# Windowed attention over cached pages on one core: values copied and spread by transfers, keys turned by quarters, prologue reordered

### Which function is being tuned?

```python
x = x + einsum('bct,bcd->bdt', x, L0_weights[cond])
q, k, v = x @ Wq.T, x @ Wk.T, x @ Wv.T                 # 8, 4 and 4 heads of 32
q, k = rope(rms(q), pos), rope(rms(k), pos)            # pos = kv_lens + t
k_blocks = k_blocks.at[blk, :, off, :].set(k)          # new rows go into the cache pages
v_blocks = v_blocks.at[blk, :, off, :].set(v)
scores = einsum('bghtd,bgsd->bghts', q, k_all) * SCALE # 128 keys back, masked by position
o = einsum('bghts,bgsd->bghtd', softmax(scores), v_all)
out = x + o @ Wo.T
```

### What was edited?

Values are no longer turned. `lay_v` copies a gathered value page set on DVE in another order (offset, group, channel), and SP then spreads it by eight transfers for each group of pages from 11 partitions onto 88, so that keys stand on the partitions as `attend` wants them. `turn_v` (PE) and `keep_v` (ACT) are gone. A key half is now 11 slots times 8 offsets, and the constants of the mask, the view of the keys in `score` and the order in `attend` follow. Key pages are turned in four quarters, one in each stage, and `project_o` is cut into two halves, one in each stage. The gather of cached value pages stands behind the mask of its tile, and the key gathers keep their place. `score` waits for `p_kept` inside, before its last matmuls, where `stage` had that wait behind `score`.

In the prologue, the row indices are made before the matches of the eight older slots, the first six rows go out between the last weight tiles, two of the three base gathers stand behind the first eight rows, the key chunks are squared and rooted at other steps, the reading back of values waits for the second page set of the keys, and values are laid back after four rotations of the queries in place of six. The output store on SP is interleaved with the spreading.

```diff
-        KEY_STEPS = ((9, 18), (19, 25), (26, 30), (31, None))
+        KEY_STEPS = ((9, 12), (17, 20), (25, 28), (29, None))
-        Q_FIRST = 5
+        Q_FIRST = 3
...
+            def spread(g, p):
+                sp.wait_ge(v_laid, 2 * g + 2)
+                if not isinstance(g, int) or g >= 2:
+                    sp.wait_ge(summed_o, 4 * g - 4)
                 for b2 in range(2):
+                    for rg in range(TPS):
+                        first = T * rg + PADDED * b2
+                        to = 1024 * b2 + 2 * P * rg
+                        sp.dma_start(VR[p][0:CH, to:to + 2 * P], V_LAID[p][first:first + SLOTS, :]).then_inc(v_spread[p][b2], 16)
...
+                for p in range(2):
+                    spread(2 * i + p, p)
+                    store(4 * i + 2 * p - 3, 1)
+                    store(4 * i + 2 * p - 2, 0)
...
+                if q == 5:
+                    pool.wait_ge(row_set, 1)
+                    pool.wait_ge(rows_filled, 16)
+                    put_rows(0, 3)
                 if q == 6:
-                    get_base(ORDER[1])
-                    get_base(ORDER[2])
...
+                    put_rows(3, 6)
+            put_rows(6, 8)
+            get_base(0)
+            get_base(1)
+            put_rows(8, NT)
...
-                cols = slice(BW // 2 * half, BW // 2 * (half + 1))
-                dve.transpose(turned[p][:, cols].rearrange("p (g k o) -> p g o k", g=G // 2, o=BLOCK),
+                cols = slice(BW // 4 * half, BW // 4 * (half + 1))
+                dve.transpose(turned[p][:, cols].rearrange("p (g k o) -> p g o k", g=G // 2, o=OFFS),
                               buf[p][:, cols].rearrange("p (g o d) -> p g o d", g=G // 2, d=HD)).then_inc(done, 1)
+            def lay_v(g, p, half):
+                dve.wait_ge(v_in[p], 16 * (g - p) + 32)
...
+                dve.tensor_copy(V_LAID[p].rearrange("p (o c g d) -> p c o g d", o=OFFS, c=2, d=HD)[:, half, :, :, :],
+                               VG[p].rearrange("p (g o d) -> p o g d", g=G, d=HD)[:, OFFS * half:OFFS * (half + 1), :, :]).then_inc(v_laid, 1)
...
+                        turn(KG, KT, k_in, kt_set, g + 1, 1 - p, 2 * b2 + c_)
...
+                    if not loop and 1 <= n <= 2:
+                        lay_v(n - 1, n - 1, c_)
+                    elif b2 == 1 and (loop or n + 1 < NT):
+                        lay_v(g + 1, 1 - p, c_)
...
-                    keep_v(j, m)
...
-            def turn_v(m):
...
+                    if m % 2 == 0:
+                        pe.wait_ge(v_spread[1 - m // 4][m // 2 % 2], 64 * (i + m // 4))
                     attend((m - 4) % 8)
...
-                if m % 2 == 0 and (loop or 6 <= j):
-                    project_o(n - 3, 1 - m // 2 % 2)
+                if loop or 6 <= j:
+                    project_o(n - 3, 1 - m // 2 % 2, m % 2)
```

More of the change, by code:

```diff
@@ L56 @@
 CH = KEYS // 2
+OFFS = BLOCK // 2
 NW = WR * B
@@ L193, in build @@
         COVER_B = ARENA[:, 1792:1792 + WR * BLOCK // 2].bitcast(BF16)
-        SAME = [region(2048 + NW * i, NW) for i in range(2)]
-        SAME_W = [region(2816 + NW * i, NW) for i in range(2)]
+        SAME = [region(23040 + NW * i, NW) for i in range(2)]
+        SAME_W = [region(23808 + NW * i, NW) for i in range(2)]
         LHS = [sb(f"lhs{i}", P)[:, :] for i in range(2)]
@@ L209, in build @@
         QT = [region(24576 + D * i, D) for i in range(2)]
-        VR = [region(25088 + 1024 * i, 1024) for i in range(2)]
+        VR = [region(6144, BW), region(25088, BW)]
         ON = [region(27136 + D * i, D) for i in range(2)]
@@ L258, in build @@
         v_in = [sem(f"v_in{i}") for i in range(2)]
[L259 to L262, removed]
+        kt_set, v_laid, q_scaled, qt_set, lower_set, mask_set, repeat_set = (sem(n) for n in (
+            "kt_set", "v_laid", "q_scaled", "qt_set", "lower_set", "mask_set", "repeat_set"))
+        scored, lowest, probs, p_turned, p_kept = (sem(n) for n in (
+            "scored", "lowest", "probs", "p_turned", "p_kept"))
+        v_spread = [[sem(f"v_spread{i}{b2}") for b2 in range(2)] for i in range(2)]
         inverted, summed_o, divided, at_set, y_done, y_set = (sem(n) for n in (
@@ L343, in _, with store @@
             out_tiles = out.rearrange("(j s) c t -> j (s c) t", s=TPS)
-            with sp.Fori(0, NG) as g:
+            def spread(g, p):
+                sp.wait_ge(v_laid, 2 * g + 2)
+                if not isinstance(g, int) or g >= 2:
+                    sp.wait_ge(summed_o, 4 * g - 4)
                 for b2 in range(2):
-                    sp.wait_ge(y_set, 2 * g + b2 + 1)
-                    sp.dma_start(out_tiles[bass.ds(2 * g + b2, 1)].rearrange("o p t -> p (o t)"),
-                                 Y[b2]).then_inc(y_sent[b2], 16)
+                    for rg in range(TPS):
+                        first = T * rg + PADDED * b2
+                        to = 1024 * b2 + 2 * P * rg
+                        sp.dma_start(VR[p][0:CH, to:to + 2 * P], V_LAID[p][first:first + SLOTS, :]).then_inc(v_spread[p][b2], 16)
+            def store(n, b2):
+                sp.wait_ge(y_set, n + 1)
+                sp.dma_start(out_tiles[bass.ds(n, 1)].rearrange("o p t -> p (o t)"), Y[b2]).then_inc(y_sent[b2], 16)
+            spread(0, 0)
+            spread(1, 1)
+            store(0, 0)
+            with sp.Fori(1, NG // 2) as i:
+                for p in range(2):
+                    spread(2 * i + p, p)
+                    store(4 * i + 2 * p - 3, 1)
+                    store(4 * i + 2 * p - 2, 0)
+            for n in range(NT - 3, NT):
+                store(n, n % 2)
             for b2 in range(2):
@@ L386, in get_base, with put_rows @@
                                             bounds_check=CACHE - 1, oob_is_err=False).then_inc(base_in[j], 16)
-            def put_rows(n):
-                pool.wait_ge(k_scaled, n + 1)
-                for j in range(*KEY_CHUNKS[n]):
+            def put_rows(a, b):
+                for j in range(a, b):
+                    for n in range(KC):
+                        if j == KEY_CHUNKS[n][0]:
+                            pool.wait_ge(k_scaled, n + 1)
                     pool.indirect_dma_start(new_rows, bass.IndirectOffsetOnAxis(row_idx[:, j:j + 1], 0), ROW[:, j, :], None,
@@ L465, in _ @@
             gather_new(1, VG, v_in, upd[1])
-            def asked(n):
-                return n // 2 + 2, (keys, values)[n % 2]
             for n in range(NT - 2):
[L473 to L483, removed]
+                g = n // 2 + 2
+                if n % 2 == 0 and g < NG:
+                    pool.wait_ge(kt_set, 2 * n + 4)
+                    gather_cache(g, *keys[:3])
+                if n % 2 == 1 and g < NG:
+                    gather_new(g, KG, k_in, upd[0])
                 pool.wait_ge(qt_set, n + 1)
@@ L488, in _ @@
                 mask(n + 2)
+                if n % 2 == 0 and g < NG:
+                    pool.wait_ge(v_laid, n + 2)
+                    gather_cache(g, *values[:3])
+                if n % 2 == 1 and g < NG:
+                    gather_new(g, VG, v_in, upd[1])
         @block.vector
@@ L588, in _ @@
                 dve.tensor_tensor(*part, ALU.mult).then_inc(tables_q, 1)
[L591 to L597, removed]
@@ L600, in _ @@
[L600 to L605, removed]
@@ L606, in _ @@
[L606 to L621, removed]
@@ L652, in rope_keys @@
                 dve.wait_ge(k_scaled, n + 1)
+            dve.wait_ge(tables_k, 4)
+            dve.wait_ge(tables_q, 4)
             rope_keys(0)
+            per_off = [P, WR, BLOCK]
+            dve.wait_ge(over_ps, 1)
+            dve.tensor_tensor(row_of.rearrange("p (j o) -> p j o", o=BLOCK), c("off").unsqueeze(1).to_broadcast(per_off),
+                              rep_row.unsqueeze(2).to_broadcast(per_off), ALU.add).then_inc(dve_step, 1)
+            steps[0] += 1
+            link(dve.tensor_scalar(lost, PS[6][:, 64:64 + WR * BLOCK], 0.0, SKIP, ALU.is_gt, ALU.mult))
+            link(dve.tensor_tensor(row_of, row_of, lost, ALU.add))
+            for by, wide, bit, at_, to in ((8, 39, 3, row_of, row_shifted), (4, 35, 2, row_shifted, row_of),
+                                           (2, 33, 1, row_of, row_shifted), (1, T, 0, row_shifted, row_of)):
+                link(dve.tensor_tensor(lost[:, 0:wide], at_[:, by:by + wide], at_[:, 0:wide], ALU.subtract))
+                link(dve.scalar_tensor_tensor(to[:, 0:wide], lost[:, 0:wide], bits[:, bit:bit + 1], at_[:, 0:wide],
+                                              ALU.mult, ALU.add))
+            dve.tensor_tensor(LHS_TOK.rearrange("p (s t) -> p s t", t=T), row_of[:, 0:T].unsqueeze(1).to_broadcast([P, TPS, T]),
+                              c("seq_in_tile").unsqueeze(2).to_broadcast([P, TPS, T]), ALU.mult).then_inc(lhs_tok_set, 1)
             dve.wait_ge(row_ps, 1)
@@ L659, in _ @@
                 rope_keys(n)
-            dve.wait_ge(idx_ps, 1)
-            dve.tensor_copy(idx_cache, PS[6][:, 0:NG]).then_inc(idx_set, 1)
```

(108 more changed lines are left out.)

49 lines of the change are left out of this document (15 added, 34 removed).

### Where does the old version spend its time?

One profiled execution on the slowest core, in us unless ns is written; L12 is line 12 of the kernel. 1 busy time (PEld: TensorE's weight loads), 2 busy tenths in 40 slices (PEclk: granted clock), 3 DMA queues, 4 the chain that ended last, 5 costly groups with the idle time before them and its releaser, 6 DMA issues.

```text
span 432.6 us, 13047 instructions
## 1 busy us (share of the span) xinstructions
PE 342.9 (79%) x5032; PEld 261.8 (61%) x5032; DVE 345.5 (80%) x637; ACT 270.9 (63%) x869; POOL 222.6 (51%) x247
## 2 busy tenths in 40 slices
PE   0399989996041003599999999999999999999996
PEld 0177878875030001377777777777777777777774
DVE  3999976899225992866798999989898998989842
ACT  1357677645010120575788888888888887888882
POOL 1323388777800104544575767667575766756200
PEclk9999999999758555555999999999999999999998
DMA  5999396122599546322234342333334343342101
GB/s 172 270 428 323 114 379 240 50 78 78 156 290 354 185 175 230 124 72 70 78 105 141 101 133 85 114 126 118 118 89 132 100 128 99 104 143 68 48 25 38
DMA packets 39894, 63.61 MB, mean 147 GB/s; under 512 B 12827, under 2 KB 34235, under 8 KB 35424
## 3 DMA queue, kind: packets, MB, share of 16 engines
q0 software_dynamic: 11760, 33.16, 23.7%
q1 hardware_dynamic: 21376, 17.59, 13.0%
q10 hardware_dynamic: 6736, 12.58, 8.9%
HBM read 93.08 MB, written 21.50 MB: 265 GB/s over the span
## 4 chain that ended last, share of the span: by engine, by line
PE 56%; DVE 16%; DMA 10%; POOL 9%; issue 7%; SPq 1%; ACT 1%; POOLq 0%; DVEq 0%
PE bank L1080 16%; PE bank L1046 12%; PE bank L1058 8%; PE bank L1067 8%; PE bank L1090 8%; POOL new_rows L392 7%; DMA arena<-new_rows 5%; PE bank L1038 4%; DVE arena L697 2%; DMA arena<-in_v_blocks,ints 2%; POOL arena L384 1%; DMA arena<-updated_v,ints 1%; DMA consts<-in_consts 1%; DVE arena L594 1%; DVE arena L593 1%
## 5 line engine op out<-in xcount | busy, mean ns | idle before, releaser
L719 DVE STREAM_TRANSPOSE arena<-arena 128x1024 f32<-128x1024 f32 x64 | 120.8, 1890 | 9.5 <-DMA arena<-updated_v,ints 9.5
L896 ACT ACTIVATE arena<-bank,arena 128x176 f32<-128x176 f32 x256 | 99.7, 405 | 17.6 <-DVE arena L727 17.6
L727 DVE TENSOR_REDUCE arena<-bank 128x2 f32<-128x352 f32 x128 | 59.9, 507 | 29.6 <-PE bank L1046 29.6
L1080 PEld LDWEIGHTS bank<-arena 88*64 88x64 f32 x2048 | 67.2, 142 | 14.3 <-issue 10.8
L1080 PE MATMUL bank<-arena 88*64 88x32 f32 x2048 | 74.4, 227 | 0.8 <-DVE arena L742 0.2
L903 ACT ACTIVATE arena<-bank 88x512 f32<-88x512 f32 x128 | 69.0, 589 | 3.1 <-PE bank L1058 3.1
L440 POOL TENSOR_SCALAR arena<-consts,small 128x176 f32<-128x176 f32 x32 | 28.2, 881 | 67.9 <-PE bank L1046 67.8
L909 ACT ACTIVATE arena<-bank 88x512 f32<-88x512 f32 x64 | 38.0, 594 | 39.6 <-PE bank L1067 39.3
L1046 PE MATMUL bank<-arena 32*64 32x176 f32 x1024 | 57.2, 341 | 0.0
L896 ACT ACTIVATION_READ_ACCUMULATOR arena<-bank,arena 128x1 f32 x256 | 52.9, 207 | 0.0
L1067 PE MATMUL bank<-consts,arena 128*88 128x128 f32 x256 | 43.5, 296 | 7.8 <-DVE arena L719 7.7
(11 more groups left out here) (137 smaller groups left out, 530.2 us busy)
## 6 DMA issues: line engine op xcount, KB each, us to landing
x_res<-in_x SPq DMA_DIRECT2D x4, 1024.0 KB, 8.5
out<-arena SPq DMA_DIRECT2D x32, 128.0 KB, 1.7
arena<-new_rows SPq DMA_DIRECT2D x3, 1024.0 KB, 15.4
arena<-new_rows ACTq DMA_DIRECT2D x3, 1024.0 KB, 18.2
updated_k<-arena SPq DMA_DIRECT2D x3, 1024.0 KB, 9.8
updated_v<-arena ACTq DMA_DIRECT2D x3, 1024.0 KB, 6.1
consts<-in_consts SPq DMA_DIRECT2D x1, 885.5 KB, 5.0
l_rows<-q_rows SPq DMA_DIRECT2D x1, 512.0 KB, 3.0
```

Of the source, the lines that this page charges most:

```text
L719: dve.transpose(turned[p][:, cols].rearrange("p (g k o) -> p g o k", g=G // 2, o=BLOCK), buf[p][:, cols].rearrange("p (g o d) -> p g o d", ...
L727: ins = dve.tensor_reduce(NMAX[m][:, 2 * r:2 * r + 2], S_PS[2 * c_ + r][:, 0:2 * KEYS].rearrange("p (y k) -> p y k", k=KEYS), AX.X, ALU.min)
L896: ins = act.activation(PR[c_][:, u, :], S_PS[2 * c_ + r][:, KEYS * y:KEYS * (y + 1)], ACT.Exp, bias=NMAX[m][:, u:u + 1], scale=-1.0, accum ...
L1080: ins = pe.matmul(O_PS[c_][64 * x:64 * (x + 1), 64 * y + HD * r:64 * y + HD * (r + 1)], PT[m % 4][0:CH, at_:at_ + 64], VR[n2][0:CH, from_: ...
```

### How long did it take before?

| What | Value |
|---|---|
| time before, median of 3 (lowest to highest) | 439.8 us (434.59 to 446.39) |
| profiled execution: its own time, its span | 434.47 us, 432.6 us |
| PE, DVE, ACT, POOL busy over the span | 342.9, 345.5, 270.9, 222.6 us |
| busy in the 120 us from 300 to 420 (inside the loop): PE, DVE, ACT, POOL | 119.63, 106.53, 101.90, 68.27 us |
| granted TensorE clock, 300 to 420; 150 to 195 | 1.00; 0.50 of full speed |
| two stages in the loop, from one `attend` to the one two stages on (chain of waits, 310.55 to 318.03) | 7.48 us |
| last rotation of the queries on DVE ends (timeline) | 160.87 us |
| chain that ended last, by engine | PE 56%, DVE 16%, DMA 10%, POOL 9%, issue 7% |

### What happened to the run time?

New time over old: 1.2885, so slower.

The changed kernel takes 561.51 us (median of 4, 561.27 to 562.74) against 437.19 us before (median of 4, 433.53 to 446.39). The ratio is 1.2885, with a 95% interval of 1.276 to 1.3011. A ratio here compares undisturbed executions alone, so it can differ from the quotient of two medians. The profiled execution has a span of 559.4 us, where that of before had 432.6 us.

What follows compares the result with a forecast made beforehand. TensorE was taken to bound the loop at full clock, VectorE close behind. From 434.5 us, 28 net in the loop and 16 in the prologue gave 390.5, stated as 392 us beside the median; range 376 to 414 us.

Steps and rivals of the forecast that it cites:

- moves work between stages and removes none: Loop: cutting the output product into halves shifts TensorE work between stages without removing any; no time counted for it.
- a two-stage period worked out at the granted clock 1.00: Loop: two stages fall from 7.48 to about 6.35 us at full clock, if nothing else becomes the bound.
- The saving of TensorE: Loop: removing the value transposes saves 0.57 us a stage after overlap, 36 us in 64 stages.
- The last step of my sum: Whole kernel: 390.5 us for an execution like the profiled one, restated as about 392 us beside the median of 439.8.
- The waits for keys: Loop: merged keys land 5.0 us after issue, with about that much time left; 8 us taken back, net gain 28 us.
- The prologue: Before the loop: earlier rows, keys read back ahead of values and no first-stage wait for values save 16 us.
- The way to the other side that I named: Loop: serial spreading and stores take 17 us per four stages, TensorE waits every group; about 450 us; chance slower 0.04.
- value copies: Loop, VectorE: two copies of 1024 elements every second pair, 1.1 to 1.3 us each; mean work 6.0 us a pair.

### Why was the prediction wrong?

I forecast 392 us; the kernel takes 561.5 us, 28.8% more than before.

**The step that failed** is the sentence that the cut of the output product "moves work between stages and removes none", and with it a two-stage period worked out at the granted clock 1.00. The cut added little work (with the halves at full clock two stages took 6.55 us, with the product whole 6.35 us). It took away the row of four 128x128 matmul instructions, one whole output product, during which TensorE's clock rose from half to full speed at the head of the loop before. The main cause of the measured time is this: the loop runs at a granted clock of 0.50 from its first matmul to its end, 5.81 us a stage, and takes 386.5 us where it took 253.9 us. With the output product alone put back whole, the changed kernel took 458.5 us. With the halves alone put into the kernel before, that took 593.3 us in place of 445.7 us, though its value transposes were still there. So the cut accounts for 103 of the 124 us from one side and for 148 us from the other, and the loss of the value transposes is not what kept the clock down.

The profile before held the hint. It showed 0.50 from 150 to 195 us and 1.00 later, and I read the 1.00 as a property of a busy engine. But TensorE had been busy without a gap for 24 us at 0.50 (from 178.70 us) before the clock rose, and it rose in the first whole product (at 203.29 us). The Trainium skill, on the page "TensorE: Matmul & The Clock Gate", section "Part 1: The HAM clock gate", says that the throttled clock is the default and activity releases it. Read as busy time, this does not hold here: in the changed kernel 120.00 of 120 us busy went with 0.50.

**The saving of TensorE was sized rightly, at full clock.** I had said 6.35 us for two stages in place of 7.48. With the product put back whole and the clock up, two stages took 6.35 us. The last step of my sum was off by itself: the same 44 us taken from the median of 439.8 us give 396 us, not 392.

**The waits for keys were named, but mis-sized.** I had taken back 8 us because merged keys land 5.0 us after their issue. With the product whole, in the slowest execution, from 205 to 430 us, DVE waited 17.6 us for them and TensorE 13.5 us behind it, and behind each such wait of TensorE the clock was down again. The merged keys come late because their gather waits until the cached keys of the group have landed. That took 7.4 to 9.2 us from issue, where it took 5.3 us before, and the change had also moved the merged gather up: it was issued 13.8 us after the cached one before, and is due 6.35 us after it now, at full clock. With the product whole and the spreading transfers cut from 88 KB to 8 KB, the cached keys landed within 7.4 us, TensorE's waits were 1.9 us in the fastest execution, and the time fell by 15 us to 443.3 us. With the product whole and nearly all rows left out of the cached-key gather the time did not fall (460.9 us). So a part of the gain that the clock left over was lost to the new transfers running beside the old gathers; what the earlier merged gather costs was not measured by itself. Even with the light spreading no gain over before is shown (443.3 beside 445.4 us on that chip): in its fastest execution the clock was at half until 243 us and again from 338 to 365 us.

**The prologue gained 5.8 us where I had counted 16.** The first rows went out 8 us earlier (56.4 against 64.5 us), but POOL issues 32 of them at about 1.3 us each with four base gathers in between, and the last one came at 112.0 us, against 110.7 before. Keys were read back in 9.4 us in place of 20.0, but four rotations of the queries now stood behind the values, and DVE ended them at 168.6 us, against 160.9. The first `attend` then waited for the spreading, with TensorE idle for 9.85 us.

**The way to the other side that I named, TensorE waiting for spread values in every group, did not happen.** After the head of the loop (215 us) it waited for them no more. The price that it gave, 450 us, was too low because it too took the full clock for granted.

DVE was no bound either: value copies took 0.68 us each, where I had estimated 1.1 to 1.3 us without naming a row for it.

### What carries over to other kernels?

Before moving or cutting matmuls, look at where TensorE's granted clock rises and what the engine ran just then; the busy share does not tell it: 120.00 of 120 us busy went with 0.50 in the changed kernel, 119.63 of 120 us with 1.00 before. A long row of large matmuls can be worth keeping whole even where halves would balance the stages better. Where nothing in a loop lifts the clock again, one wait can cost the rest of the loop: with the halves kept and a row of large matmuls added once, the clock was up for ten stages, fell behind a wait of 2.34 us and stayed at half from there on. When a transfer replaces engine work, compare it with the transfers that already run in the same stretch: here a part of the freed time went to gathers that landed later. And where a transfer waits for another one, check that a shorter period still leaves time for both.

### What did the runs show of the hardware?

In the changed kernel TensorE stayed at a granted clock of 0.50 (its 1.2 GHz level) in every window from 200 to 540 us, busy in 339.5 of those 340 us. In the kernel before and in those with a whole product or an added row, it went to 1.00 (2.4 GHz) during a row of four or more 128x128 matmul instructions on 256 columns.

Such a row did not lift it each time. With the product whole and light spreading, the products at 207, 219 and 230 us passed at half clock, and the one at 241 us lifted it; with the product whole and full spreading, the one at 208 us did, that at 220 us did not, and that at 232 us did. With halves and value transposes, it rose at one half product, at 558 us, after more than fifty at which it had not. The kernel before, unchanged, took 434.7 us at a mean granted clock of 0.895 in one execution and 458.0 us at 0.838 in another. I have no run that tells what decides between these.

In the stages without value transposes the full clock was lost behind waits of TensorE of 2.0 to 3.2 us, with the cached-key gather emptied also behind waits of 1.4 and 1.5 us, and once behind one of 0.42 us; ten stages without such a wait held it, and single waits of 0.41 and 0.59 us did not cost it. In the kernel before no wait of the loop was longer than 0.16 us between the rise and 428 us, so nothing here shows what a wait does beside the value transposes. The Trainium skill, on the page "TensorE: Matmul & The Clock Gate", section "HAM oscillation — how this bites in real kernels", says that waits for transfers between bursts of matmuls bring the slow clock back. The falls here agree in kind; the waits on that page are of about 3 to 5 us, and those here were shorter.

An indirect gather whose rows were nearly all left out still took 6.7 to 8.5 us from issue to landing in four groups, and at most 6.2 us in three, right behind another gather and beside the spreading. The gather with all its rows took 5.3 us before, 7.4 to 9.2 us beside eight spreading transfers of 88 KB for each group, and at most 7.4 us beside eight of 8 KB.
